# Fifth phase of a two-level block product: seven half-size products per pair of tiles in place of eight, in two runs; its low-rank product in the sixth phase

### Which function is being tuned?

```python
# x: 32 sequences x 128 rows x 2048; ids: one adapter of 32 for each sequence; rank 16
result = jnp.einsum('bsd,od->bso', x, base_weight) + base_bias
A, Bw = lora_A_w[adapter_ids], lora_B_w[adapter_ids]
h = jnp.einsum('bsd,brd->bsr', x, A)
lora_out = jnp.einsum('bsr,bor->bso', h, Bw)
return x + (result + lora_out).astype(x.dtype)
```

### What was edited?

P4 is no longer a plain product of 16 tiles. It works on 8 pairs of tiles (a 256x1024 block by the 1024x1024 weights in `w_sums[2]`) with the seven half-size products of the Winograd form, each with 4 chunks of depth and 512 columns for one tile. A first run does four of them for all pairs (`left`: a11, s1, a12, a22); these also carry the 32 columns of A, and their 512 columns lie halved in two banks (288 and 256 columns). A second run does the other three (`right`: s2, s4, s3), each into one bank of 512. x is loaded once for each run. The sums go into `keep`, by DVE out of PSUM (`keep_m1` and the others), with one copy by ACT for each pair and run. The weight sums that this needs (`r_sums`) are made in P5, with those for P3, which were made in P4 before. P4 has no low-rank product: in P7 the lower half of the stacked operands brings it in, with two more matmuls of 512 columns after chunk 4 of the next tile (`last_low_rank`). The copies of the pieces of B move within P4.

```diff
-H_PHASES = (P1, P2, P5, P4)
-LORA_PHASES = (P2, P4, P7, P3)
-H_ENDS = (P2, P4)
+H_PHASES = (P1, P2, P5)
+LORA_PHASES = (P2, P7, P3)
+H_ENDS = (P2,)
...
-MAIN = {P1: (0, 0), P2: (0, 1), P6: (1, 0), P5: S1, P4: (1, 1), P7: (0, 0)}
+MAIN = {P1: (0, 0), P2: (0, 1), P6: (1, 0), P5: S1, P7: (0, 0)}
...
-INNER_PREP = {8: 8, 11: 9}
+INNER_PREP_FROM = 1
+INNER_PREP = 4
...
+LEFT = (("a11", 0, (0, 0)), ("s1", 1, 1), ("a12", 0, (1, 0)), ("a22", 1, 2))
+RIGHT = {"s2": 0, "s4": (1, 1), "s3": 3}
+PRODUCTS = [(p, name) for p in range(PAIRS) for name, _, _ in LEFT] + [(0, "s2"), (1, "s2")]
+for _p in range(PAIRS):
+    PRODUCTS += [(_p, "s4"), (_p, "s3")] + ([(_p + 2, "s2")] if _p + 2 < PAIRS else [])
+L4 = len(LEFT)
+LEFTS = L4 * PAIRS
+CELLS = len(PRODUCTS)
+CELL_WEIGHTS = [what for _, _, what in LEFT] + [RIGHT[name] for name in ("s2", "s4", "s3")]
+XX, YY, ZZ = (0, 1), (2, 3), (4, 5)
+AA, BB = (0, 2, 6), (1, 3)
+CELL_BUFFERS = ((0, 1), (3, 5), (2, 4))
+RIGHT_LOAD = {PAIRS // 2 - 1 + n: n for n in range(L4)}
...
+            def outer_quadrant(unit, rows, columns):
+                k = HC * rows + 2 * unit
+                return w_sums[2, k:k + 2, :, columns * BANK:(columns + 1) * BANK].rearrange("k p n -> p k n")
+            def inner_quadrant(n, rows, columns):
+                n -= KC
+                return outer_quadrant(n, rows, columns) if n < 2 else quadrant(n - 2, rows, columns)
+            def inner_sum_of(which, n):
+                n -= KC
+                return r_sums[which, n] if n < 2 else q_sums[which, n - 2]
...
-                nc.scalar.activation(h_stack[:], turned[:, 0:ROWS], COPY).then_inc(h_ready, 1)
+                top, low = slice(0, P // 2), slice(P // 2, P)
+                did = nc.scalar.activation(h_stack[top], turned[top, 0:ROWS], COPY)
+                if tile.ph == P7:
+                    nc.scalar.activation(h_both[top], turned[top, 0:ROWS], COPY, scale=-1.0)
+                    did = nc.scalar.activation(h_both[low], turned[low, 0:ROWS], COPY)
+                did.then_inc(h_ready, 1)
...
+            def copy_m1(p):
+                act.wait_ge(cell_used, product_at(p, "a11") + 1)
+                act.wait_ge(m1_free, p)
+                if p == 0:
+                    act.wait_ge(lora_done, TILES)
+                nc.scalar.activation(in_two(M1_OWN), two_banks(XX, AC, AC + BANK // 2), COPY).then_inc(m1_copied, 1)
+            def copy_m6(p):
+                act.wait_ge(cell_used, product_at(p, "s2") + 1)
+                if p == 0:
+                    act.wait_ge(yy_read, PAIRS)
+                    act.wait_ge(xx_read, PAIRS)
+                if p >= 2:
+                    act.wait_ge(bb_read, p - 1)
+                nc.scalar.activation(acc_all[:, BB[p % 2]], acc_all[:, AA[p % 3]], COPY).then_inc(m6_copied, 1)
...
+            def keep_m1(p):
+                rows = kept(2 * p + 1, 0)
+                dve.wait_ge(m1_copied, p + 1)
+                nc.vector.tensor_tensor(rows, rows, M1_OWN, ALU.add).then_inc(m1_kept, 1)
+            def keep_m5(p):
+                t = 2 * p + 1
+                h = h_part[:, t * AC:(t + 1) * AC]
+                dve.wait_ge(cell_used, product_at(p, "s1") + 1)
+                nc.vector.tensor_tensor(h, acc_all[:, YY[0], 0:AC], h, ALU.add).then_inc(h_half, 1)
+                dve.wait_ge(m1_kept, p + 1)
+                nc.vector.tensor_tensor(in_two(M1_OWN), two_banks(YY, AC, AC + BANK // 2), in_two(M1_OWN),
+                                        ALU.add).then_inc(yy_read, 1)
+                dve.wait_ge(yy_read, p + 1)
+                rows = in_two(keep[:, 2 * p * HALF:2 * (p + 1) * HALF])[:, :, BANK:]
+                m5 = M1_OWN.rearrange("p (c n) -> p c n", c=1).to_broadcast([P, 2, BANK])
+                nc.vector.tensor_tensor(rows, rows, m5, ALU.add).then_inc(m1_free, 1)
+            def keep_c11(p):
+                dve.wait_ge(cell_used, product_at(p, "a12") + 1)
+                total_h(2 * p, acc_all[:, XX[0], 0:AC])
+                rows = in_two(kept(2 * p, 0))
+                nc.vector.tensor_tensor(rows, two_banks(XX, AC, AC + BANK // 2), rows, ALU.add).then_inc(xx_read, 1)
+            def keep_m4(p):
+                dve.wait_ge(cell_used, product_at(p, "a22") + 1)
+                dve.wait_ge(m1_kept, p + 1)
+                dve.wait_ge(h_half, p + 1)
+                total_h(2 * p + 1, acc_all[:, ZZ[0], 0:AC])
+                rows = in_two(kept(2 * p + 1, 0))
+                nc.vector.tensor_tensor(rows, two_banks(ZZ, AC, AC + BANK // 2), rows, ALU.add).then_inc(zz_read, 1)
+            def keep_c12(p):
+                dve.wait_ge(cell_used, product_at(p, "s4") + 1)
+                rows = kept(2 * p, 1)
+                nc.vector.tensor_tensor(rows, acc_all[:, BB[p % 2]], rows, ALU.add).then_inc(bb_read, 1)
+            def keep_m7(p):
+                dve.wait_ge(cell_used, product_at(p, "s3") + 1)
+                rows = in_two(keep[:, (2 * p + 1) * HALF:(2 * p + 2) * HALF])
+                m7 = acc_all[:, AA[p % 3]].rearrange("p (c n) -> p c n", c=1).to_broadcast([P, 2, BANK])
+                nc.vector.tensor_tensor(rows, m7, rows, ALU.add).then_inc(aa_read, 1)
...
+            def cells():
+                for g in range(CELLS):
+                    p, name = PRODUCTS[g]
+                    if g == 0:
+                        read_out(Tile(P5, PAIRS - 1, 1))
+                        dve.wait_ge(acc_read, tiles_before(P7))
+                    cell_low(g + 2)
+                    cell_a_low(g + 2)
+                    if name == "a11" and p:
+                        keep_m4(p - 1)
+                    if name == "s1":
+                        keep_m1(p)
+                    if name == "a12":
+                        keep_m5(p)
+                    if name == "a22":
+                        keep_c11(p)
+                    if g == LEFTS:
+                        keep_m4(PAIRS - 1)
+                    if g >= LEFTS and PRODUCTS[g - 1][1] == "s4":
+                        keep_c12(PRODUCTS[g - 1][0])
+                    if g >= LEFTS and PRODUCTS[g - 1][1] == "s3":
+                        keep_m7(PRODUCTS[g - 1][0])
+                    if g + 3 < CELLS:
+                        cell_sums(g + 3)
+                    if g < 2:
+                        cell_w_low(6 + g)
+                    if g < LEFTS and name == "a11" and 1 <= p < 5:
+                        piece_low(PIECE_IN[P4][p - 1])
+                    if name == "s1" and p - 1 in RIGHT_LOAD:
+                        cell_w_low(2 * L4 + RIGHT_LOAD[p - 1])
+                    if g in (LEFTS, LEFTS + 1):
+                        cell_w_low(2 * L4 + 4 + g - LEFTS)
+                    if g in P7_SPLIT:
+                        w_low(P7, P7_SPLIT[g])
+                    if g == CELLS - 3:
+                        sum_x(Tile(P7, 0, 0))
+                    if g == CELLS - 2:
+                        x_low(Tile(P7, 0, 0))
...
+            def last_low_rank(tile):
+                j = tile.j
+                pe.wait_ge(p7_kept, row(tile) + 1)
+                for o in range(2):
+                    mm = nc.tensor.matmul(acc[j][:, o], h_both[:], b_stack[:, j, o * BANK:(o + 1) * BANK],
+                                          start=False, stop=True, skip_group_check=True)
                 mm.then_inc(lora_done, 1)
...
+                    if back.ph == P7 and k == LAST_LORA_AFTER:
+                        last_low_rank(back)
...
+            def left(g):
+                p, o = divmod(g, L4)
+                name = LEFT[o][0]
+                at = {"a11": XX, "s1": YY, "a12": XX, "a22": ZZ}[name]
+                pe.wait_ge(cell_lo_done, g + 1)
+                pe.wait_ge(cell_a_ready, g + 1)
+                if p == 0:
+                    pe.wait_ge(w_lo_done, UNITS_BEFORE[P4] + 2 * o + 2)
+                    if name != "a12":
+                        pe.wait_ge(acc_read, tiles_before(P7) - (1 if name != "a22" else 0))
+                elif name != "a12":
+                    pe.wait_ge({"a11": xx_read, "s1": yy_read, "a22": zz_read}[name], p)
+                if name == "a12":
+                    pe.wait_ge(m1_copied, p + 1)
+                again = name == "a12"
+                w = cell_units(o)
+                wide, half = AC + BANK // 2, BANK // 2
+                for k in range(HC):
+                    lows = w_lo[:, slot(P4, 2 * o + k // 2), k % 2 * BANK:(k % 2 + 1) * BANK]
+                    hi, lo = part_of(x_hi, g)[:, k], part_of(x_lo, g)[:, k]
+                    first, end = k == 0 and not again, k == HC - 1
+                    nc.tensor.matmul(acc_all[:, at[0], 0:wide], hi, w[:, k, 0:wide], start=first, stop=False,
+                                     skip_group_check=again)
+                    nc.tensor.matmul(acc_all[:, at[0], RANK:wide], lo, w[:, k, RANK:wide], start=False, stop=end,
+                                     skip_group_check=again)
```

(165 more changed lines are left out.)

447 lines of the change are left out of this document (341 added, 106 removed).

### What does the profiler show before the change?

One profiled execution on the slowest core, in us unless ns is written; L12 is line 12 of the kernel. 1 busy time (PEld: TensorE's weight loads), 2 busy tenths in 40 slices (PEclk: granted clock), 3 DMA queues, 4 the chain that ended last, 5 costly groups with the idle time before them and its releaser, 6 DMA issues.

```text
span 1289.7 us, 18188 instructions
## 1 busy us (share of the span) xinstructions
PE 1280.0 (99%) x7064; PEld 1183.6 (92%) x7064; DVE 624.4 (48%) x939; ACT 251.3 (19%) x470; POOL 90.9 (7%) x68
## 2 busy tenths in 40 slices
PE   9999999999999999999999999999999999999998
PEld 9999999999998888899999999999988888878887
DVE  5444344344545444542222443344445454698886
ACT  4111221111221000121111222112212211222221
POOL 0000010000000000000000000001000000042323
PEclk9999999999999999999999999999999999999999
DMA  5576774565778777752224455466658877976661
GB/s 204 180 260 241 257 260 153 227 236 209 273 253 273 251 245 234 253 191 105 88 85 153 153 172 170 136 229 234 238 209 287 297 269 258 317 261 240 234 231 72
DMA packets 86960, 278.47 MB, mean 216 GB/s; under 512 B 9554, under 2 KB 18818, under 8 KB 86914
## 3 DMA queue, kind: packets, MB, share of 16 engines
q1 hardware_dynamic: 86914, 277.94, 62.0%
HBM read 185.61 MB, written 92.82 MB: 216 GB/s over the span
## 4 chain that ended last, share of the span: by engine, by line
PE 97%; DMA 1%; DVE 1%; issue 0%; SPq 0%; ACT 0%; DVEq 0%; ACTq 0%
PE acc L1392 38%; PE acc L1399 28%; PE acc L1385 18%; PE acc L1483 4%; PE acc L1485 4%; PE acc L1487 4%; PE acc L1447 2%; DMA out<-keep 1%; PE acc L1507 1%; PE turned L1436 0%; DVE keep L1179 0%; DMA a_raw<-aT 0%; DVE w_raw L1164 0%; DVE x_lo L1186 0%; DVE pool L1106 0%
## 5 line engine op out<-in xcount | busy, mean ns | idle before, releaser
L1399 PE MATMUL acc<-w_lo,x_hi 128*128 128x320 f32 (+2 forms) x2048 | 661.7, 336 | 0.0
L1392 PE MATMUL acc<-w_hi,x_hi 128*128 128x352 f32 x1536 | 477.1, 324 | 0.8 <-ACT w_hi L800 0.8
L1392 PE MATMUL acc<-w_hi,x_lo 128*128 128x352 f32 (+1 forms) x1536 | 471.8, 321 | 0.0
L1399 PEld LDWEIGHTS acc<-w_lo,x_hi 128*128 128x128 f32 x2048 | 381.4, 188 | 21.4
L1392 PEld LDWEIGHTS acc<-w_hi,x_hi 128*128 128x128 f32 x1536 | 285.8, 189 | 1.0 <-DVE w_hi L1012 0.9
L1392 PEld LDWEIGHTS acc<-w_hi,x_lo 128*128 128x128 f32 x1536 | 285.7, 188 | 0.0
L792 ACT ACTIVATE x_hi<-pool 128x1024 fp32r<-128x1024 f32 x94 | 99.2, 1055 | 551.0 <-PE acc L1399 286.1
L1385 PE MATMUL acc<-w_hi,x_hi 128*128 128x512 f32 x512 | 196.1, 393 | 0.0
L1385 PE MATMUL acc<-w_hi,x_lo 128*128 128x512 f32 x512 | 196.0, 393 | 0.0
L980 DVE TENSOR_TENSOR x_lo<-pool,x_hi 128x1024 fp32r<-128x1024 f32 x94 | 114.7, 1220 | 36.6 <-ACT x_hi L792 36.6
L1385 PEld LDWEIGHTS acc<-w_hi,x_hi 128*128 128x128 f32 x512 | 95.4, 187 | 22.0
(11 more groups left out here) (82 smaller groups left out, 937.6 us busy)
## 6 DMA issues: line engine op xcount, KB each, us to landing
pool<-xT SPq DMA_DIRECT2D x138, 512.0 KB, 5.3
pool<-wT SPq DMA_DIRECT2D x40, 512.0 KB, 5.0
out<-pool SPq DMA_DIRECT2D x36, 512.0 KB, 2.8
w_sums<-pool SPq DMA_DIRECT2D x32, 512.0 KB, 3.5
w_raw<-w_sums SPq DMA_DIRECT2D x32, 512.0 KB, 5.6
s_sums<-pool SPq DMA_DIRECT2D x32, 512.0 KB, 7.7
pool<-s_sums SPq DMA_DIRECT2D x32, 512.0 KB, 4.9
b_stack<-b_stacks SPq DMA_DIRECT2D x64, 200.0 KB
```

Source lines behind the costliest of these rows:

```text
L1392: return nc.tensor.matmul(acc[j][:, o, low:high], xs, w_hi[:, s, base + o * COLS_A + low:base + o * COLS_A + high], start=(k == 0 and part ...
L1399: return nc.tensor.matmul(acc[j][:, o, low:low + n], x_hi[:, j, k], w_lo[:, slot(ph, k), first:first + n], start=False, stop=end and (ph n ...
```

### What were the times without the change?

| | before |
|---|---|
| median of 3 runs | 1292.4 us (1291.55 to 1292.65) |
| profiled execution, own time | 1291.45 us |
| its span | 1289.7 us |
| PE busy | 1280.0 us, 99%, 7064 matmuls |
| DVE busy | 624.4 us, 48% |
| ACT busy | 251.3 us, 19% |
| POOL busy | 90.9 us, 7% |
| chain that ended last | PE 97% |
| moved by DMA | 278.47 MB, mean 216 GB/s |

### Faster or slower?

The edit hardly moved the run time (+0.46%).

The changed kernel takes 1297.51 us (median of 5 runs, 1296.92 to 1299.69) against 1292.4 us before: ratio 1.0046, 95% interval 1.0031 to 1.0061. It is slower, by 5 to 6 us, where 19 us less were forecast. The profiled execution took 1299.13 us; its span is 1297.4 us.

What follows compares the result with a forecast made beforehand. The prediction took TensorE to bound the kernel where the change acts, in P4. From 1292.4 us it took off 24.1 us of TensorE's work and added 5 us of waits: 1273 us, range 1266 to 1284.

Steps and rivals of the forecast that it cites:

- TensorE's work: Matmuls of P4 and P7: 167.6 us in the new form against 191.7 us removed, so 24.1 us less.
- a line through the costs of 352 and 512 columns: TensorE's matmul cost: about 0.43 ns a column plus 0.01 us fixed, giving 0.119 us at 256 columns.
- What comes back as waits: TensorE waiting on VectorE's dependent operations in P4 and at P7's first tile, put at 5 us.
- the start of P7: P7's first tile needs fresh blocks loaded, summed and split behind the last products; within the 5 us for waits.
- The load on VectorE: In P4, a dozen short dependent operations per pair, with VectorE estimated 85 to 95% busy.
- slow case: P4 read-outs 20% longer than products, P7 late: TensorE waits over 30 us, about 1299 us; chance of slower 0.05.
- The smaller terms: P7 gets 7.3 us more matmuls; P4's first run takes 94.1 us, its second 65.7 plus 0.5 us.
- the moved weight sums: Weight sums moved into P5, where VectorE was said to have room; no time was added for them.

### Why was the prediction wrong?

The prediction was 1273 us, in a range of 1266 to 1284, with 0.92 on faster; the kernel took 1297.5 us, 5 us more than before.

- **TensorE's work: right.** It forecast 24.1 us less of matmuls, with 256 columns at 0.119 us, by a line through the costs of 352 and 512 columns. The trace has the six matmuls of a chunk of the first run at 0.74 us (0.735 forecast). With the cause below taken away, four pairs of tiles run with 0.1 us of gaps in 48 us.
- **What comes back as waits: this step failed.** It set 5 us, from how busy VectorE would be and from the start of P7. TensorE did not wait at all at the start of P7, but 16.8 us in P4, and the main cause was in neither place. **The changed kernel is slower because P4 now copies a piece of B in each of four pairs in a row, and such a round (three stores issued, the next load, split by ScalarE and VectorE) takes 16.9 us where a pair has 11.8 us of products.** Three rounds make 3 x 5.1 = 15 us. With the four copies left out altogether, TensorE's waits in P4 fell to 3.7 us, the first run of P4 from 115.2 to 98.4 us and the kernel to 1279.9 us, 17.6 us less. Before the change, the same copies came every 24 us, and a round fitted in.
- **How it reaches TensorE.** The piece itself is needed only in P7. But ScalarE's program has its split between two products' operands, and ScalarE waited there 23.3 us in all for the load, VectorE 18.6 us for ScalarE, and TensorE 13.8 us for these two at the start of a product. SyncE too waits for a split before it can store it, and issues the later loads of x and A behind that. In one round its queue is empty from 771.7 to 776.1 us, when the split is done; then come the stores, the load of the next piece and the loads of x. The Trainium skill, "DMA: Bandwidth & Descriptors", section "Anatomy of one DMA — SWDGE (gpsimd) path", says that the DMA engines wait on no semaphore and that a wait is held by the issuing sequencer; the trace agrees as far as SyncE's queue shows it, by that pause. The section is on transfers issued by GpSimd, these are issued by SyncE.
- **The diff had said it.** It put one copy into each of four pairs, where there had been one in every second tile (24 us), and the text above the diff says that the copies move; the prediction has no term for it. It did not work out the length of a loop that goes through SyncE, a transfer, ScalarE, VectorE and buffers that the next piece needs again. The trace of the kernel before has the parts: 4.0 us for the issue of the three stores, 8.7 us from issue to landing of a load (median of the four in P4), 1.05 and 1.2 us for the two halves of the split. That is 15 us, an estimate from these rows, and already over the 11.8 us of a pair.
- **The load on VectorE: wrong in size.** It was put at 85 to 95% in P4. Without the pieces it was busy 35.3 of 48 us in four pairs of the first run, 73%, and TensorE hardly waited; in the second run, with the pieces long done, it was busy 55.1 of 68 us, 81%. The prediction's slow case, VectorE's read-outs 20% longer than the products and 1299 us, came within 2 us of the measured time by luck, as the mechanism was another: with most of the first run's sums left out, the round of the pieces kept its 17.0 us and 6.4 us of the time came back.
- **The smaller terms.** P7 grew by 8.6 us (7.3 forecast). The second run took 68.1 us (66.2), since its first matmuls ran at the lower clock after a wait of 3.0 us. P3 grew by 5.3 us, where nothing was forecast. TensorE's waits in it rose from 2.7 to 5.7 us, and between 1145 and 1165 us its clock was 0.83. P3 took 172.9 to 175.6 us in all five variants of the changed kernel, with and without the copies in P4, so this is not the pieces; what in the change does it was not tried, and the cause stays open. P4 began 1.5 us later, where the moved weight sums had been put at nothing. These terms, with 98.4 us in place of 94.1 for the first run, are why even without the pieces the kernel takes 1279.9 and not 1273 us.
- **A cause can be moved instead of removed.** With the copies put into P6 in place of P4, the first run of P4 fell to 98.4 us just the same, and P6 took the 15 us; the kernel took 1296.6 us. With the copies kept in P4 at distances of two, two and one pair, it took 1290.0 us. The load issued ahead of the stores gave no clear gain (1296.9 us): it landed in 3.7 to 5.6 us in place of 10.5, but the split then waited nearly as long (22.4 us in place of 23.3) for the stores to free its buffer.

### What carries over to other kernels?

When a stage gets shorter, look at all that was hung on its steps: a side job that goes through SyncE, a transfer and two engines has a period of its own, and it must be compared with the new length of a step, not with the load of any engine. Work the loop out from the rows of before (issue, landing, each operation, and the store that must free the buffer), and take the longer of its sides. And read a variant by stages: one that moves the cause shows almost no change in the total.

### What did the runs show of the hardware?

- A matmul with its own weight load costs 0.119 to 0.12 us at 256 columns, about 0.160 at 352 and 0.228 at 512, start to start; at 256 columns the cost still lies on the line through the wider ones, so down to there the weight load does not show.
- A transfer of 512 KB that lands in 5.6 us as the median of the loads of x took 10.5 to 10.9 us in the three rounds of the pieces, where it is issued right behind three stores of 512 KB. With the load issued ahead of the stores and nothing else changed, it landed in 3.7 to 5.6 us, and the stores were the last to land, 11.8 to 12.9 us after issue.
- A short wait can cost more than its own length, and need not. TensorE waited 3.0 us ahead of 793.1 us and its granted clock stayed at 1.00. After the 3.0 us ahead of the second run, the granted clock was at the lower of its two levels, 1.2 GHz, and matmuls of 512 columns started 0.43 us apart (timeline of TensorE, after):

```profile
859.42 0.73 PE L2043 MATMUL acc<-w_hi,eye 128*128 128x512 f32 x2 [2.99 <-DVE keep L1509]
...
861.14 0.63 PE L2030 MATMUL acc<-w_hi,x_hi 128*128 128x512 f32 x1
861.57 0.63 PE L2031 MATMUL acc<-w_hi,x_lo 128*128 128x512 f32 x1
```

From 863.8 us on they start 0.23 us apart. The Trainium skill, "TensorE: Matmul & The Clock Gate", section "Wait — 56ns, not 53.3ns?", gives 426.7 ns for 512 columns at 1.2 GHz, and the trace agrees (0.43 us). For 2.4 GHz it gives 215.7 ns; here, with a weight load for each matmul, it is 0.228 us, and the measurement decides.
